# Evidence scores of a one-core transformer kernel as three float32r products, and an earlier place for two weight cuts

## The chip, the core and the metric

The kernel runs on one core of a Trainium2 chip: TensorE (PE, the matrix engine), VectorE (DVE), ScalarE (ACT), GpSimd (POOL), and the queue of SyncE (SP) that issues most transfers. The metric is the device time of one execution in microseconds (us), lower is better. All arithmetic must keep float32 accuracy, so a product is either a float32 matmul or a sum of float32r matmuls over operands that are cut into a high part (the value rounded to float32r) and a low part (the rest).

## What is computed

Four layers follow each other on x, 2048 tokens of 256 features, with a context of 1601 tokens. Layers 0, 1 and 3 are attentions with 16 heads of 16 features and feed-forward blocks. The change lies in layer 2, which has one wide attention over the context ("evidence") and a mixture of three experts:

```python
nx = _layer_norm(x, ln_gamma, ln_beta)
q = nx @ Wq
k = prototype_bank @ Wk          # the 1601 context tokens
v = prototype_bank @ Wv
scores = jnp.einsum('bth,bph->btp', q, k) * H ** (-0.5)      # H = 256
weights = jax.nn.softmax(scores, axis=-1)
evidence = jnp.einsum('btp,bph->bth', weights, v)
combined = jnp.concatenate([nx, evidence, anchor], axis=-1)
router_probs = jax.nn.softmax(combined @ router_W + router_b, axis=-1)
h = jax.nn.silu(jnp.einsum('btc,ecr->bter', combined, e_w1) + e_b1)
expert_out = jnp.einsum('bter,erh->bteh', h, e_w2) + e_b2
routed = jnp.sum(expert_out * router_probs[..., None], axis=-2)
g = jax.nn.sigmoid(jax.nn.silu(combined @ gate_w1 + gate_b1) @ gate_w2 + gate_b2)
return x + g * (routed @ out_w + out_b)
```

## The kernel before

The program is a row of phases. Each phase is a block in which every engine has its own written instruction order, joined by semaphores, and no engine enters the next block before all have left the last one. Layer 2 is made of these phases:

- `qkv` with `norm_phase` and `projection_phase`: the norm, then TensorE makes jobs of two contraction halves each (`feature_jobs`: keys and queries of 512 or 65 columns, `token_jobs`: values). In `take_feature` (L539) VectorE copies a job's result from one of four PSUM buffers into `q2T` or `k2T`. TensorE may start job i when job i-4 has been taken.
- `evidence_phase` (from 2543.5 us in the trace): 16 tiles t of 128 queries. `score(t)` (L1252) makes 128 x 1601 scores in four PSUM banks, as key blocks of 512, 512, 512 and 65 columns with KD = 2 contraction halves each, in float32. VectorE takes the maximum (L1301) and scales it (L1303), ScalarE takes the exponential with its sum (L1327), VectorE the reciprocal (L1305) and the normalised row (L1307). `turn(t)` (L1263) transposes the tile in 13 pieces on TensorE, in groups of four that ScalarE saves (L1319) through two buffers. `weigh` (L1276) multiplies the turned probabilities of four tiles by the values, in quarters that are spread over the steps. TensorE's order is score(t), a quarter of weigh if t is at least 5, turn(t-1). score(t) waits until the exponential of t-1 has read the banks. ScalarE's order is exponential of t, save of t-1.
- `fold_phase` (from 2783.4 us): TensorE makes the router's logits (L1397, 3 columns for each product), waits for the loads and for `b2bc` (L1447, VectorE), and multiplies the second expert weights by the output weights (L1407); ScalarE (L1425) and VectorE (L1463) take the results as high and low parts. Beside it the first expert weights and the gate weights are cut in two: `cut(n)` is a ScalarE copy of the high part (L1414) and a VectorE subtraction for the low part (L1438). Cuts 0 to 2 (gate 1, gate 2, expert 0) stand ahead of the folded weights, cuts 3 and 4 (experts 1 and 2) behind them. The float32 sources wait in a staging tile `w1_stage` and in the memory of `ctxT`, whose content is kept aside in DRAM. ScalarE's last instruction is the router's exponential, VectorE's last ones are its sum, reciprocal and product.
- `expert_phase` (from about 2833 us): it first cuts x in two (L1586 on ScalarE, L1614 on VectorE), then TensorE runs float32r products in threes (L1559, L1572).

Of the kernel before, what the change touches and what calls it, by code (L numbers as in the profile page):

```python
# [13 lines left out]
P = 128  # L14
# [11 lines left out]
NE = 3  # L26
# [426 lines left out]
def projection_phase(nc, m, nload, feature_jobs, token_jobs, rope, operands=None):  # L453
# [14 lines left out]
    with ExitStack() as ctx:  # L468
# [11 lines left out]
        stored = len(split) > 0  # L480

        @block.sync
        def _(sp):
# [111 lines left out]
        def _(act):  # L595
# [6 lines left out]

            lag = 2 if rope else 0
# [15 lines left out]
    for s in (s_pr, s_tk):  # L619
        s.advance(NJ)  # L620
    if rope:
        for s in (s_rot, s_rv, s_f2, s_d):
            s.advance(NF)
# [588 lines left out]
def evidence_phase(nc, m, d, qT, kT, evT, stage):  # L1212
# [3 lines left out]
        "av_done", "acc_saved"))  # L1216
    GROUPS = [(g, min(g + 4, NC2)) for g in range(0, NC2, 4)]
    NGR = len(GROUPS)
    SC = 1.0 / D ** 0.5
    with ExitStack() as ctx:  # L1220
# [3 lines left out]
        probsT = sb("probsT", [P, 2, NC2, CH])  # L1224
        mx = sb("mx", [P, NT])
# [10 lines left out]
        @block.sync  # L1236
        def _(sp):
            a, _, gate1, gate2 = stage
# [52 lines left out]
        def _(dve):  # L1291
# [19 lines left out]
        def _(act):  # L1311
# [10 lines left out]

            for t in range(NT + 1):
                if t < NT:
# [8 lines left out]
    for s in (s_sc, s_mx, s_nb, s_e, s_rd, s_pn):  # L1333
# [8 lines left out]
def fold_phase(nc, m, d, nxT, evT, weights, b2o, prob, stage):  # L1342
# [6 lines left out]
    s_sa, s_sb, s_wh, s_wl = (m.sig[n] for n in ("stage_a", "stage_b", "w1_high", "w1_low"))  # L1349
# [3 lines left out]
    a, b, gate1, gate2 = stage  # L1353
    cuts = [(gate1, gw1r), (gate2, gw2r)] + [((a, b, a)[e], [t[:, e] for t in w1r]) for e in range(NE)]
    with ExitStack() as ctx:
# [7 lines left out]
        ones = sb("ones", [P, P])  # L1363
        logit = sb("logit", [P, NT, NE])
# [8 lines left out]
        def _(sp):  # L1373
# [37 lines left out]
        def _(act):  # L1411
# [4 lines left out]
            act.wait_ge(s_sb.sem, s_sb.at(32))  # L1416
            cut(0)
            cut(1)
            act.wait_ge(s_sa.sem, s_sa.at(16))
            cut(2)  # L1420
            for i in range(NE * (RT + 1)):
# [4 lines left out]
            act.wait_ge(s_sb.sem, s_sb.at(48))  # L1426
            cut(3)
            act.wait_ge(s_sa.sem, s_sa.at(32))
            cut(4)
            act.wait_ge(s_rs.sem, s_rs.at(1))  # L1430
            nc.scalar.activation(rexp[:, :, :], logit[:, :, :], ACT.Exp).then_inc(s_re.sem, 1)

        @block.vector
        def _(dve):
# [6 lines left out]
            for n in range(3):  # L1441
# [26 lines left out]
            cut(3)  # L1468
# [12 lines left out]
    s_sb.advance(48)  # L1481
    s_sa.advance(32)
    for s in (s_wh, s_wl):
# [12 lines left out]
def expert_stage(m, spare):  # L1496
# [4 lines left out]
    blocks = lambda t, k, n: t[:, 0:k * n].rearrange("p (k n) -> p k n", k=k)  # L1501
    gate2 = spare[:, KC * D:KC * D + KD * D].rearrange("p (k n) -> p k n", k=KD)
    return blocks(flat, KC, RH), blocks(spare, KC, RH), blocks(spare, KC, D), gate2
# [191 lines left out]
r_shifted r_exp r_sum r_recip r_probs gate_ready gate_biased gate_open y_summed y_taken router_in stage_a stage_b ctx_back  # L1695
# [3 lines left out]
def build(nc, d, out):  # L1699
# [11 lines left out]
    with ExitStack() as ctx:  # L1711
# [33 lines left out]
        def feature(w, wcol, src, n_src, bias, parts, keep=None):  # L1745

            jobs = []
            for c0 in range(0, n_src, CH):
                n = min(CH, n_src - c0)
                for f in range(KD):  # L1750
# [3 lines left out]
                    kept = None if keep is None else keep[:, f, c0:c0 + n]  # L1754
                    jobs.append((lhs, rhs, n, None if bias is None else bias + f, store, kept, c0))
# [28 lines left out]
        def qkv(norm, q, k, v, rope, k_src, nk, operands, more_loads=(), keep=None):  # L1784

            with ExitStack() as cx:
# [15 lines left out]
                if not store and v[2] is not None:  # L1802
# [3 lines left out]
                             None if store else keep[1])  # L1806
# [22 lines left out]
        with ExitStack() as l2:  # L1829
            stage = expert_stage(m, l2.enter_context(nc.sbuf_tensor("w1_stage", [P, 2 * KD * RH], F32)))  # L1830
            with ExitStack() as cx:
                m.v = cx.enter_context(nc.sbuf_tensor("v_sb", [P, NT, D], F32))
                q2T = cx.enter_context(nc.sbuf_tensor("q2T", [P, KD, T], F32))
                k2T = cx.enter_context(nc.sbuf_tensor("k2T", [P, KD, NS2], F32))
# [73 lines left out]
```

## Time and profile before

| | |
|---|---|
| runs (three) | 4793.4, 4797.61 (median), 4798.31 us |
| the profiled execution | 4791.8 us, of which the span from first to last instruction is 4790.0 us |
| mean granted clock of TensorE | 0.93 |
| evidence stage | 2543.5 to 2783.4 us |
| fold stage | 2783.4 us to the first expert product at 2834.5 us |

The profile is one execution, read by the trace of each engine. A timeline row has the start in us from the span's start, the length, the engine, the line, the operation, the tiles (output before the arrow), the shape and how many like instructions were merged; in brackets is the idle time before it and who ended it. A float32 matmul is recorded as two matmuls with a weight load each, a float32r matmul as one. The ends of matmuls are modelled and overlap the next start, so the distance between starts is the better measure. The granted clock is 1.00 at 2.4 GHz and 0.50 at 1.2 GHz.

### The profile page before, as it was taken

How to read it: one execution, taken by the hardware profiler on the slowest of the kernel's cores; microseconds unless marked ns; L12 is line 12 of the kernel's file. 1: busy time of each engine (PE TensorE's matmuls, PEld its weight loads, DVE VectorE, ACT ScalarE, POOL GpSimd, SP SyncE). 2: the span in 40 equal slices, each digit the busy share in tenths (PEclk: the TensorE clock that was granted, in tenths of full speed). 3: DMA queues.
4: the chain of work that ended last, by engine and by line, in shares of the span. 5: the costliest groups of instructions: out<-in, count | busy, mean ns of one | idle time of the engine just before them, and what ended most of it. 6: DMA issues, size and time to landing. Idle time of an engine off the chain costs nothing. (4 is left out here: it accounts for less than half of the span.)

```text
span 4790.0 us, 61907 instructions
## 1 busy us (share of the span) xinstructions
PE 4383.2 (92%) x24152; PEld 2138.9 (45%) x24152; DVE 3458.6 (72%) x6168; ACT 2669.2 (56%) x3084; POOL 172.4 (4%) x180
## 2 busy tenths in 40 slices
PE   5899999889999897999988989879999997999998
PEld 3333333444444473444444478733333343444447
DVE  5699999568988655888852224558999954888864
ACT  2277777517777631777751224316777761677764
POOL 0000000000000011000010000010000011000002
PEclk9599999969999995999998989959999996999999
DMA  6400000150000005000000010160000006000001
GB/s 172 78 12 12 8 12 8 33 112 12 12 15 12 22 25 103 12 15 12 12 11 29 0 36 1 37 110 8 12 12 9 11 19 126 10 13 12 15 5 37
DMA packets 80678, 144.89 MB, mean 30 GB/s; under 512 B 16721, under 2 KB 34706, under 8 KB 77983
## 3 DMA queue, kind: packets, MB, share of 16 engines
q1 hardware_dynamic: 72084, 121.49, 10.0%
q10 hardware_dynamic: 8302, 19.44, 2.6%
q8 instruction: 191, 3.13, 0.3%
q14 instruction: 101, 0.83, 0.1%
HBM read 96.61 MB, written 44.27 MB: 29 GB/s over the span
## 5 line engine op out<-in xcount | busy, mean ns | idle before, releaser
L856 DVE TENSOR_REDUCE at_mpart<-at_mxp 128x1 f32<-128x512 f32 x4352 | 2716.0, 683 | 355.3 <-PE at_mxp L739 355.1
L828 ACT ACTIVATE at_probs<-at_scores 128x1024 f32<-128x1024 f32 (+1 forms) x2272 | 2197.9, 1021 | 810.5 <-PE at_scores L753 802.9
L739 PE MATMUL at_mxp<-kst,qst 49*128 49x512 f32 x4352 | 1782.6, 473 | 158.3 <-PEq L468 87.9
L739 PEld LDWEIGHTS at_mxp<-kst,qst 49*128 49x128 f32 x4352 | 750.8, 195 | 1481.5 <-DVE at_mpart L856 1250.1
L764 PE MATMUL at_acc<-at_probs,at_vst 128*32 128x512 f32 (+1 forms) x9088 | 1222.3, 610 | 2.8 <-ACT at_probs L828 2.5
L753 PE MATMUL at_scores<-qst,kst 51*128 51x512 f32 (+1 forms) x4544 | 1121.0, 431 | 14.3 <-ACT at_probs L828 14.3
L753 PEld LDWEIGHTS at_scores<-qst,kst 51*128 51x128 f32 (+1 forms) x4544 | 546.2, 186 | 172.0 <-ACT at_probs L828 111.1
L764 PEld LDWEIGHTS at_acc<-at_probs,at_vst 128*32 128x32 f32 (+1 forms) x9088 | 179.4, 108 | 275.9 <-issue 262.9
L997 DVE RECIPROCAL op_rd<-op_po 128x16 f32<-128x16 f32 x80 | 18.7, 234 | 195.6 <-PE op_po L950 195.3
L820 ACT COPY at_vst<-at_scores 128x256 f32<-128x256 f32 (+1 forms) x71 | 26.4, 372 | 230.2 <-PE at_scores L772 230.2
L510 PE MATMUL pj_ps<-attn,w 128*128 128x512 f32 x256 | 125.0, 632 | 27.3 <-DVE attn L541 22.8
L743 PEld LDWEIGHTS at_mxp<-kst,qst 49*128 49x128 f32 x768 | 106.7, 199 | 75.3 <-DVE at_mpart L859 37.7
L1665 DVE TENSOR_TENSOR ex_hid_low<-ctxT,ex_hid_high 128x512 fp32r<-128x512 f32 x56 | 38.7, 691 | 139.4 <-ACT ex_hid_high L1600 139.4
L1161 DVE TENSOR_TENSOR ff_hid_low<-ff_hid,ff_hid_high 128x512 fp32r<-128x512 f32 x64 | 47.6, 745 | 101.8 <-ACT ff_hid_high L1148 101.7
L743 PE MATMUL at_mxp<-kst,qst 49*128 49x66 f32 x768 | 117.1, 284 | 3.7
L1301 DVE TENSOR_REDUCE ev_mx<-ev_ps 128x1 f32<-128x1601 f32 x16 | 29.2, 1825 | 120.9 <-PE ev_ps L1252 120.9
L1596 ACT ACTIVATE ctxT<-ex_pu,mod 128x512 f32<-128x512 f32 x56 | 38.5, 688 | 139.9 <-PE ex_pu L1559 121.5
L387 POOL TENSOR_SCALAR nm_xn<-x_sb,x_mean_var,nm_rstd 128x256 f32<-128x256 f32 x32 | 41.9, 1318 | 1919.6 <-DVE nm_rstd L368 1919.6
L859 DVE TENSOR_REDUCE at_mpart<-at_mxp 128x4 f32<-128x264 f32 x192 | 78.3, 428 | 44.3 <-PE at_mxp L743 44.3
L1252 PE MATMUL ev_ps<-k2T,q2T 128*128 128x512 f32 (+1 forms) x256 | 101.5, 553 | 4.6 <-ACT ev_probs L1327 3.8
L601 ACT CAST pj_parts<-attn 128x512 fp32r<-128x512 f32 (+1 forms) x48 | 27.9, 587 | 135.3 <-DMA k_parts<-pj_parts 81.7
L1141 ACT ACTIVATE ff_hid<-ff_pu,mod 128x512 f32<-128x512 f32 x64 | 44.2, 690 | 103.2 <-PE ff_pu L1100 103.1
(216 smaller groups left out, 3570.7 us busy)
## 6 DMA issues: line engine op xcount, KB each, us to landing
qst<-q_parts SPq DMA_DIRECT2D x450, 64.0 KB, 2.3
q_parts<-pj_parts SPq DMA_DIRECT2D x40, 512.0 KB, 3.6
k_parts<-pj_parts SPq DMA_DIRECT2D x34, 512.0 KB, 10.3
kst<-k_parts ACTq DMA_DIRECT2D x36, 200.1 KB, 12.5
kst<-k_parts SPq DMA_DIRECT2D x36, 200.1 KB, 11.6
kst<-k_parts ACTq DMA_DIRECT2D x24, 256.0 KB, 15.7
kst<-k_parts SPq DMA_DIRECT2D x24, 256.0 KB, 14.8
qst<-m_scratch SPq DMA_DIRECT2D x160, 8.0 KB
```

The source lines that it names most:

```text
L387: nc.gpsimd.tensor_scalar(xn[:, t, :], m.x[:, t, :], m.x_mean_var[:, t, 0:1], rstd[:, t:t + 1], ALU.subtract, ALU.mult).then_inc(s_np.sem, 1)
L510: last = pe.matmul(ps[:, i % 4, 0:n], w[k], x[k], start=(k == 0), stop=(k == KD - 1))
L739: last = pe.matmul(mxp[:, n % 3, 0:width], qst[rows, u % QRING, i, qt * P:(qt + 1) * P], kst[rows, g, i, key:key + width], start=True, sto ...
L743: last = pe.matmul(mxp[:, n % 3, t * rest:(t + 1) * rest], qst[rows, u % QRING, i, t * P:(t + 1) * P], kst[rows, g, i, rest_key:nk], start ...
L753: return pe.matmul(scores[0:r, j, :], kst[rows, U % NG, j // 2, s * P:s * P + r], qst[rows, U % QRING, j // 2, :], start=True, stop=True)
L764: last = pe.matmul(acc[32 * j:32 * j + 2 * DH, :], vst[0:r, s, g * HG + j, :], probs[0:r, G % 2, j, :], start=(s == 0), stop=(s == KT - 1))
L828: nc.scalar.activation(probs[0:r, G % 2, 2 * half:2 * half + 2, :], scores[0:r, 2 * half:2 * half + 2, :], ACT.Exp, scale=1.0 / DH ** 0.5) ...
L856: nc.vector.reduce_max(mpart[:, u % 2, e, i * QT + qt, part:part + 1], mxp[:, n % 3, 0:whole[part][1]], AX).then_inc(s_mt.sem, 1)
L859: nc.vector.reduce_max(mpart[:, u % 2, e, i * QT:(i + 1) * QT, part], mxp[:, n % 3, 0:QT * rest].rearrange("p (t n) -> p t n", n=rest), AX ...
L1141: nc.scalar.activation(hid[:, i % RG, :], pu[:, i % RU, :], ACT.Gelu, bias=cols(m.mod, b1_col + f)).then_inc(s_g.sem, 1)
L1161: nc.vector.tensor_tensor(hr[1][:, i % RG, :], hid[:, i % RG, :], hr[0][:, i % RG, :].bitcast(F32), ALU.subtract).then_inc(s_hl.sem, 1)
L1252: last = pe.matmul(ps[:, b, 0:n], qT[:, k, t * P:(t + 1) * P], kT[:, k, b * CH:b * CH + n], start=(k == 0), stop=(k == KD - 1))
```

## The change

The scores become three float32r products for each float32 one: high q x high k, high q x low k, low q x high k (the product of the low parts is left out). For that the keys leave the projection in two parts (ScalarE copies the high one, VectorE subtracts), padded from 1601 to 1602 columns, and the queries are cut tile by tile in the evidence stage, one tile ahead, in two buffers. In the fold stage the staging tile is gone: expert 0 and gate 1 are staged in `ctxT` during the evidence stage, gate 2 and expert 1 are loaded by the fold stage itself into tiles of their own, expert 2 goes where expert 0 was. Cuts 0 to 3 (expert 0, gate 1, gate 2, expert 1) stand ahead of the folded weights, cut 4 (expert 2) behind, and the router's exponential ahead of them.

```diff
@@ projection_phase
+        paired = [f for f in range(NF) if isinstance(feature_jobs[f][5], tuple)]
+        @block.gpsimd
+        def _(pool):
+            if paired:
+                for t in m.k2:
+                    nc.gpsimd.memset(t[:, :, NS2:NS2 + NS2 % 2].bitcast(F32), 0.0)
 # take_feature, VectorE:
+            if f in paired:
+                high, low = kept
+                engine.wait_ge(s_p1.sem, s_p1.at(paired.index(f) + 1))
+                nc.vector.tensor_tensor(low, ps[:, f % 4, 0:n], high.bitcast(F32), ALU.subtract).then_inc(s_tk.sem, 1)
+                return
 # ScalarE:
+            for i, f in enumerate(paired):
+                act.wait_ge(s_pr.sem, s_pr.at(f + 1))
+                nc.scalar.copy(feature_jobs[f][5][0], ps[:, f % 4, 0:feature_jobs[f][2]]).then_inc(s_p1.sem, 1)
@@ evidence_phase
+    PASSES = ((0, 0), (0, 1), (1, 0))
+        q2 = [sb(n, [P, 2, KD, P], F32R) for n in ("q_high", "q_low")]
 # SyncE:
-            for dst, src in ((gate1, d["L2_xcond_gate_w1"][0:2 * D, :]), (gate2, d["L2_xcond_gate_w2"])):
-                sp.dma_start(dst[:, :, :], src.rearrange("(k p) n -> p k n", p=P)).then_inc(s_sb.sem, 16)
             sp.wait_ge(s_out.sem, s_out.at(16))
-            sp.dma_start(a[:, :, :], stage_source(d, 0)).then_inc(s_sa.sem, 16)
+            sp.dma_start(first[:, :, :], stage_source(d, 0)).then_inc(s_sa.sem, 16)
+            sp.dma_start(gate1[:, :, :], d["L2_xcond_gate_w1"][0:2 * D, :].rearrange("(k p) n -> p k n", p=P)
+                         ).then_inc(s_sb.sem, 16)
 # TensorE, score(t):
                 pe.wait_ge(s_e.sem, s_e.at(t))
+                pe.wait_ge(s_ql.sem, s_ql.at(t + 1))
                 for b in range(4):
-                    n = min(CH, NS2 - b * CH)
+                    n = min(CH, NS2 + NS2 % 2 - b * CH)
                     for k in range(KD):
-                        last = pe.matmul(ps[:, b, 0:n], qT[:, k, t * P:(t + 1) * P], kT[:, k, b * CH:b * CH + n],
-                                         start=(k == 0), stop=(k == KD - 1))
+                        for x, y in PASSES:
+                            last = pe.matmul(ps[:, b, 0:n], q2[x][:, t % 2, k, :], k2[y][:, k, b * CH:b * CH + n],
+                                             start=(i == 0), stop=(i == 3 * KD - 1))
+                            i += 1
 # VectorE, ahead of the maximum of tile t (ScalarE's cut_q, a copy, stands ahead of the exponential):
+            def cut_q(t):
+                dve.wait_ge(s_qh.sem, s_qh.at(t + 1))
+                nc.vector.tensor_tensor(q2[1][:, t % 2, :, :], qT[:, :, t * P:(t + 1) * P],
+                                        q2[0][:, t % 2, :, :].bitcast(F32), ALU.subtract).then_inc(s_ql.sem, 1)
+            cut_q(0)
+                if t + 1 < NT:
+                    cut_q(t + 1)
@@ fold_phase
+        second = sb("second", [P, KC, RH])
+        gate2 = sb("gate2", [P, KD, D])
 # SyncE, behind its other loads:
-            sp.wait_ge(s_wl.sem, s_wl.at(2))
-            sp.dma_start(b[:, :, :], stage_source(d, 1)).then_inc(s_sb.sem, 16)
-            sp.wait_ge(s_wl.sem, s_wl.at(3))
-            sp.dma_start(a[:, :, :], stage_source(d, 2)).then_inc(s_sa.sem, 16)
+            sp.dma_start(gate2[:, :, :], d["L2_xcond_gate_w2"].rearrange("(k p) n -> p k n", p=P)
+                         ).then_inc(s_sc.sem, 16)
+            sp.dma_start(second[:, :, :], stage_source(d, 1)).then_inc(s_sd.sem, 16)
+            sp.wait_ge(s_wl.sem, s_wl.at(1))
+            sp.dma_start(first[:, :, :], stage_source(d, 2)).then_inc(s_sa.sem, 16)
 # ScalarE: cut(0) to cut(3), each behind the wait for its load, then
+            act.wait_ge(s_rs.sem, s_rs.at(1))
+            nc.scalar.activation(rexp[:, :, :], logit[:, :, :], ACT.Exp).then_inc(s_re.sem, 1)
             for i in range(NE * (RT + 1)):
                 ...
-            act.wait_ge(s_sb.sem, s_sb.at(48))
-            cut(3)
             act.wait_ge(s_sa.sem, s_sa.at(32))
             cut(4)
-            act.wait_ge(s_rs.sem, s_rs.at(1))
-            nc.scalar.activation(rexp[:, :, :], logit[:, :, :], ACT.Exp).then_inc(s_re.sem, 1)
 # VectorE:
-            for n in range(3):
+            for n in range(4):
                 cut(n)
...
-            cut(3)
             cut(4)
```

## Rows read from the trace of the kernel before

**Rows 1.** The page: span, and each engine's busy us, share and instructions

```profile
span 4790.0 us, 61907 instructions
PE 4383.2 (92%) x24152; PEld 2138.9 (45%) x24152; DVE 3458.6 (72%) x6168; ACT 2669.2 (56%) x3084; POOL 172.4 (4%) x180
```

**Rows 2.** Stretches: length, busy us of PE, PEld, DVE, ACT, POOL, clock, DMA

```profile
2543.50:2612.80 69.30, 51.80 (x148) 27.03 (x149) 15.99 (x20) 16.54 (x27) 0.00 (x0) 0.80 0.15 51
2612.80:2783.40 170.60, 166.03 (x526) 82.67 (x525) 40.42 (x52) 40.36 (x70) 0.02 (x1) 1.00 0.00 0
```

**Rows 3.** Timeline of TensorE, early tiles of the evidence stage

```profile
2553.09 8.49 PE L1252 MATMUL ev_ps<-k2T,q2T 128*128 128x512 f32 x16 [3.83 <-ACT ev_probs L1327]
...
2565.89 1.33 PE L1263 MATMUL ev_pt<-ident_sb,ev_probs 128*128 128x128 f32 x5 [3.42 <-ACT ev_probsT L1319]
...
2604.84 8.14 PE L1252 MATMUL ev_ps<-k2T,q2T 128*128 128x512 f32 x16
```

**Rows 4.** Timeline of VectorE and ScalarE, the first tile of the stage

```profile
2549.31 1.83 DVE L1301 TENSOR_REDUCE ev_mx<-ev_ps 128x1 f32<-128x1601 f32 x1 [6.14 <-PE ev_ps L1252]
...
2543.51 1.28 ACT L1327 ACT_TABLE_LOAD   x1 [38.28 <-PEq L468]
2551.36 1.60 ACT L1327 ACTIVATE ev_probs<-ev_ps,ev_nb 128x1601 f32<-128x1601 f32 x1 [6.56 <-DVE ev_nb L1303]
```

**Rows 5.** Timeline of TensorE, a late tile: score and the weigh behind it

```profile
2738.33 5.71 PE L1252 MATMUL ev_ps<-k2T,q2T 128*128 128x512 f32 x16
2743.87 5.37 PE L1276 MATMUL ev_po<-ev_probsT,v_sb 128*128 128x512 f32 x12
```

**Rows 6.** Timeline of all engines, the fold stage and the next stage's start

```profile
2785.68 26.09 PE L1397 MATMUL fo_pr<-ew_rw,attn 128*128 128x3 f32 x128 [3.31 <-DMA ew_rw<-in_L_xcond_router_W]
...
2794.61 1.27 DVE L1447 TENSOR_SCALAR fo_b2bc<-fo_ones,fo_b 128x128 f32<-128x128 f32 x6 [5.25 <-DMA ew_gb<-in_L_xcond_gate_b]
...
2813.73 0.37 ACT L1425 CAST ew_w_high<-fo_ps 128x256 fp32r<-128x256 f32 x1 [26.69 <-PE fo_ps L1407]
...
2825.70 1.90 ACT L1414 CAST ew_w_high<-w_stage 128x2048 fp32r<-128x2048 f32 x1
...
2827.63 2.29 DVE L1438 TENSOR_TENSOR ew_w_low<-w_stage,ew_w_high 128x2048 fp32r<-128x2048 f32 x1 [0.91 <-ACT ew_w_high L1414]
...
2829.84 2.28 DVE L1438 TENSOR_TENSOR ew_w_low<-ctxT,ew_w_high 128x2048 fp32r<-128x2048 f32 x1
...
2832.56 0.21 DVE L1475 TENSOR_TENSOR r_prob<-fo_rexp,fo_rmax 128x48 f32<-128x48 f32 x1
2833.04 2.18 ACT L1586 CAST ex_x_high<-attn 128x512 fp32r<-128x512 f32 x4 [3.51 <-PEq L1355]
...
2834.53 0.76 PE L1559 MATMUL ex_pu<-ex_x_high,ew_gw_high 128*128 128x512 f32 x1 [8.28 <-DVE ex_x_low L1614]
```

**Rows 7.** Timeline of TensorE in the expert stage: float32r products at both clock levels

```profile
2835.09 0.63 PE L1559 MATMUL ex_pu<-ex_x_high,ew_gw_low 128*128 128x512 f32 x1
2835.52 0.63 PE L1559 MATMUL ex_pu<-ex_x_low,ew_gw_high 128*128 128x512 f32 x1
...
2841.92 0.39 PE L1559 MATMUL ex_pu<-ex_x_high,ew_w_high 128*128 128x512 f32 x1
...
2844.64 0.28 PE L1572 MATMUL ex_py<-ew_gw_high,ex_hid_high 128*128 128x256 f32 x1
```

**Rows 8.** Weight loads of 66-column products: four in a timeline; their group on the page

```profile
1478.72 0.52 PEld L743 LDWEIGHTS at_mxp<-kst,qst 49*128 49x128 f32 x4 [0.52 <-DVE at_mpart L856]
...
L743 PEld LDWEIGHTS at_mxp<-kst,qst 49*128 49x128 f32 x768 | 106.7, 199 | 75.3 <-DVE at_mpart L859 37.7
```

**Rows 9.** A stretch of an early score (columns as in rows 2)

```profile
2603.00:2609.00 6.00, 5.28 (x10) 2.81 (x11) 1.22 (x2) 1.90 (x6) 0.00 (x0) 0.50 0.00 0
```

**Rows 10.** Timeline of VectorE, the projection: one take of keys

```profile
2520.78 0.69 DVE L539 COPY k2T<-pj_ps 128x512 f32<-128x512 f32 x1 [1.02 <-PE pj_ps L510]
```

**Rows 11.** Transfers from 2780 to 2826 us in 40 slices: GB/s

```profile
GB/s 0 0 0 9 57 376 406 344 374 150 296 374 399 404 362 98 36 0 0 0 0 0 0 0 0 0 0 0 0 0 0 0 0 0 0 0 0 0 0 0
```

More of the change, by code:

```diff
@@ L1208, in ffn_phase, with evidence_phase @@
         m.sig["x_stats"].advance(NT)
-def evidence_phase(nc, m, d, qT, kT, evT, stage):
+def evidence_phase(nc, m, d, qT, k2, evT, stage):
     s_sc, s_mx, s_nb, s_e, s_rd, s_pn, s_tr, s_ts, s_ev, s_es = (m.sig[n] for n in (
@@ L1321, in save_turned, with cut_q @@
                                    ).then_inc(s_ts.sem, 1)
+            def cut_q(t):
+                nc.scalar.copy(q2[0][:, t % 2, :, :], qT[:, :, t * P:(t + 1) * P]).then_inc(s_qh.sem, 1)
+            cut_q(0)
             for t in range(NT + 1):
+                if t + 1 < NT:
+                    cut_q(t + 1)
                 if t < NT:
@@ L1332, in evidence_phase @@
     s_out.advance(16)
-    for s in (s_sc, s_mx, s_nb, s_e, s_rd, s_pn):
+    for s in (s_sc, s_mx, s_nb, s_e, s_rd, s_pn, s_qh, s_ql):
         s.advance(NT)
@@ L1348, in fold_phase @@
         "router_in", "r_ready", "r_logits", "r_max", "r_shifted", "r_exp", "r_sum", "r_recip"))
-    s_sa, s_sb, s_wh, s_wl = (m.sig[n] for n in ("stage_a", "stage_b", "w1_high", "w1_low"))
+    s_sa, s_sb, s_sc, s_sd, s_wh, s_wl = (m.sig[n] for n in (
+        "stage_a", "stage_b", "stage_c", "stage_d", "w1_high", "w1_low"))
     w1r, gw1r, gw2r, gb2, rw, w2r = weights
@@ L1352, in fold_phase @@
     KC = 2 * KD
-    a, b, gate1, gate2 = stage
-    cuts = [(gate1, gw1r), (gate2, gw2r)] + [((a, b, a)[e], [t[:, e] for t in w1r]) for e in range(NE)]
+    first, gate1 = stage
     with ExitStack() as ctx:
@@ L1363, in fold_phase @@
         ones = sb("ones", [P, P])
+        second = sb("second", [P, KC, RH])
+        gate2 = sb("gate2", [P, KD, D])
+        cuts = [(first, [t[:, 0] for t in w1r]), (gate1, gw1r), (gate2, gw2r), (second, [t[:, 1] for t in w1r]),
+                (first, [t[:, 2] for t in w1r])]
         logit = sb("logit", [P, NT, NE])
@@ L1480, in fold_phase @@
     s_hi.advance(NE * RT)
-    s_sb.advance(48)
     s_sa.advance(32)
+    for s in (s_sb, s_sc, s_sd):
+        s.advance(16)
     for s in (s_wh, s_wl):
@@ L1743, in build, with feature @@
         setup_phase(nc, m, d)
-        def feature(w, wcol, src, n_src, bias, parts, keep=None):
+        def feature(w, wcol, src, n_src, bias, parts, keep=None, keep2=None):
             jobs = []
@@ L1754, in feature @@
                     kept = None if keep is None else keep[:, f, c0:c0 + n]
+                    if keep2 is not None:
+                        kept = tuple(t[:, f, c0:c0 + n] for t in keep2)
                     jobs.append((lhs, rhs, n, None if bias is None else bias + f, store, kept, c0))
@@ L1827, in build @@
         until_l1.close()
[L1829 to L1834, printed above, removed]
-                qkv((1e-5, c["ln2g"], c["ln2b"]), ("L2_xcond_Wq", 0, None), ("L2_xcond_Wk", 0, None),
-                    ("L2_xcond_Wv", 0, None), False, m.ctxT, NS2, None, keep=(q2T, k2T))
-                evidence_phase(nc, m, d, q2T, k2T, evT, stage)
-            with ExitStack() as cx:
-                weights = expert_weights(nc, cx)
-                b2o = cx.enter_context(nc.sbuf_tensor("b2o", [P, NE, D], F32))
-                prob = cx.enter_context(nc.sbuf_tensor("r_prob", [P, NT, NE], F32))
-                fold_phase(nc, m, d, hT, evT, weights, b2o, prob, stage)
-                expert_phase(nc, m, hT, evT, weights, b2o, prob)
+        stage = expert_stage(m)
+        with ExitStack() as cx:
+            m.v = cx.enter_context(nc.sbuf_tensor("v_sb", [P, NT, D], F32))
+            q2T = cx.enter_context(nc.sbuf_tensor("q2T", [P, KD, T], F32))
+            k2 = [cx.enter_context(nc.sbuf_tensor(n, [P, KD, NS2 + NS2 % 2], F32R)) for n in ("k2_high", "k2_low")]
+            m.k2 = k2
+            qkv((1e-5, c["ln2g"], c["ln2b"]), ("L2_xcond_Wq", 0, None), ("L2_xcond_Wk", 0, None),
+                ("L2_xcond_Wv", 0, None), False, m.ctxT, NS2, None, keep=(q2T, k2))
+            evidence_phase(nc, m, d, q2T, k2, evT, stage)
+        with ExitStack() as cx:
+            weights = expert_weights(nc, cx)
+            b2o = cx.enter_context(nc.sbuf_tensor("b2o", [P, NE, D], F32))
+            prob = cx.enter_context(nc.sbuf_tensor("r_prob", [P, NT, NE], F32))
+            fold_phase(nc, m, d, hT, evT, weights, b2o, prob, stage)
+            expert_phase(nc, m, hT, evT, weights, b2o, prob)
         attend(False, (1e-6, c["l3"] + 2, c["l3"]), ("L3_xcond_qkv_w", 0, c["l3q"]), ("L3_xcond_qkv_w", D, c["l3k"]),
```

24 lines of the change are left out of this document (15 added, 9 removed).

## The prediction

> **What bounds the kernel now.** I read the page first: TensorE is busy 92% of the 4790.0 us span, VectorE 72%, ScalarE 56% [rows 1]. That average says little about one stage, so the next view is busy time by stretch. The diff touches three stretches: the end of the projections of layer 2, the evidence stage (from 2543.5 us), and the fold stage (2783.4 to 2834.5 us). The evidence stage has two halves [rows 2]: in the first 69.3 us TensorE is busy 51.80 us at a mean granted clock of 0.80, in the next 170.6 us it is busy 166.03 us at 1.00. The timeline of TensorE shows why. While there is nothing to weigh (tiles t = 0 to 4), a score block of 16 records is followed by a first turn, an idle of 3.42 us that ScalarE's save of the turned probabilities ends, a second turn, and the next score [rows 3]. That idle holds the softmax chain: maximum 1.83 us, exponential 1.60 and a few short steps [rows 4]. From t = 5 on a weigh block of 5.4 us or more lies behind each score, and the same chain (3.83 us of idle between the first two scores [rows 3]) is over before the turn asks for it: TensorE goes from one block into the next [rows 5]. So in both halves the score block lies on the path, and what it loses the stage loses, as long as nothing else becomes late. The fold stage is bound by TensorE (router logits 26.09 us, then the folded weights) up to 2826.3 us, and then by a tail of weight cuts on ScalarE and VectorE up to the expert stage's first product at 2834.53 us [rows 6].
>
> **Part 1, the score products.** A tile's score was 3 key blocks of 512 and one of 65 columns, 2 contraction halves each: 8 float32 products, which the trace records as 16, two for each: 12 long and 4 short ones [rows 3]. From the score's first record to the weigh behind it is 2743.87 - 2738.33 = 5.54 us at full clock [rows 5]. The new tile has 3 x 2 x 3 = 18 float32r products of 512 columns and 6 of 66. The long form stands in the expert stage, same rows, columns and own weights each: twelve of them from 2841.92 to 2844.64 us, so 2.72/12 = 0.227 us each [rows 7]. For the short form the nearest row is the maximum pass of the attention: four products of 66 columns with 128 weight columns, whose four weight loads last 0.52 us from the first start to the last end, one of them 0.20 us, so their starts lie (0.52 - 0.20)/3 = 0.11 us apart [rows 8]; it has 49 rows instead of 128. The lower end is half of that, 0.055 us, should only the streaming count; the upper is twice it, 0.22. I take 0.11, since it was measured on the form. New score: 18 x 0.227 + 6 x 0.11 = 4.09 + 0.66 = 4.75 us, 0.79 us less, 16 tiles: **-12.6 us** (-17.9 with the lower end, -2.0 with the upper). All of it counts: for t = 5 to 15 TensorE never waits, and for t = 0 to 4 the next score starts a fixed chain after the last one ends.
>
> The Trainium skill ("TensorE: Matmul & The Clock Gate", section "Back-to-back issue gap") gives N/2.4 + 2.5 ns, 216 ns for 512 columns, for products alone. The trace has 227 with a weight load each; by the page's figure the new score would be 4.55 us and this term -15.8 us. I go by the row.
>
> **The clock in the first six tiles.** Score blocks 1 to 5 last from 8.49 us (the first of the five) to 8.14 us (the last), 38.7 us together [rows 3], where five at full clock would be 5 x 5.71 = 28.6 [rows 5]: 10.1 us go to stretches at the 1.2 GHz level that follow the idle times, as from 2603 to 2609 us, where the granted clock is 0.50 [rows 9]. The idle times stay as long as they are, so I let the low stretches stay as long too, and the loss with them: 0. If they shrank with the block it would be 10.1 x 0.79/5.54 = 1.4 us less; that they grow is a rival.
>
> **Part 2, keys in two parts.** Each of the 8 key jobs of the projection gets a ScalarE copy to the high part and a VectorE subtraction where a VectorE copy of 0.692 us stood. ScalarE was idle there for 38.28 us [rows 4], and its cast of this shape takes 2.18/4 = 0.55 us [rows 6]; the subtraction reads as much as the copy. A job's copy of 0.69 us comes after 1.02 us of idle on VectorE, so jobs are 1.71 us apart [rows 10], and four PSUM buffers stand between, so TensorE does not wait: 0. Behind VectorE's new wait for ScalarE only later takes are queued, and after the last key job four query jobs and 13 value jobs still follow. Without that cover it would be about 0.6 us a job, 5 us. The memset of the two pad columns on GpSimd is one element a row, at the start: 0.
>
> **Part 3, queries in two parts.** A tile gets a ScalarE copy and a VectorE subtraction of 128 x 256, priced at 0.37 us by the cast of 256 columns in the fold stage [rows 6] and at about as much, 0.4 us, for the subtraction. For tile t+1 they stand ahead of the exponential and the maximum of tile t, in the idle that these engines have during every score (6.56 us and 6.14 us at the least [rows 4]); with a 4.75 us score there is still room for 0.8 us, and the two buffers come free with the exponential that score t+1 waits for anyway. What is queued behind them (maximum, exponential) is not ready by then: 0. Only tile 0 has nothing ahead of it. TensorE started 0.05 us into the stage; now it waits for a copy, a subtraction and two handovers. The expert stage's start is the same chain on 512 columns, 2833.04 to 2834.53 us = 1.49 us [rows 6]; less 0.18 and 0.20 us for the narrower operations it is 1.1: **+1.1 us**. The table load of 1.28 us [rows 4] comes after the first copies and ends long before the first exponential.
>
> **Part 4, the fold stage.** Before, cuts 0 to 2 ran early, cuts 3 and 4 after the folded weights: ScalarE 1.90 us each from 2825.70 us, VectorE 2.29 and 2.28 us, the second low part ending at 2832.12, then 0.65 us more until the router's shares are done, then the next stage [rows 6]. Now only cut 4 is left at the end: ScalarE starts it at the same point, 1.90 us, and VectorE's 2.29 us end about 2829.9: **-2.2 us**. The exponential of the router, moved ahead of the folded weights, stands in the wait for the first of them (26.69 us [rows 6]). SP's queue: gate2 (256 KB) and the second block (1024 KB) go out behind the 2.1 MB already there (3 x 512, 256 and 2 x 128 KB); before, 4.24 MB in all were in by about 2799 us mostly at 296 to 406 GB/s [rows 11], and the new order brings them at that rate too. So cut 3, behind 2.1 + 1.3 MB of the 4.2, has its data by about 2797 us, its 1.90 + 2.29 us and the 1.27 us of the bias broadcast, which TensorE's second loop waits for, are over by about 2803 us, 8 us before the router ends at 2811.8 us. If that cover were gone each late us would cost one. I bound the term between -4.2 and +1 us: the clock is low when the expert stage starts (products 0.43 us apart [rows 7]), and a shorter idle before it could save about 2 us of that or nothing. The load of gate 1, now behind expert 0's in the evidence stage, has over 200 us of cover.
>
> **Sum.** -12.6 + 0 + 0 + 1.1 - 2.2 = -13.7 us. The profiled execution took 4791.8 us (span 4790.0 and 1.8 around it), so 4778.1; the median of the runs shown is 4797.6, 5.8 us more, so I forecast **4783.9 us**, 0.29% less.
>
> **Rivals.** (a) *The clock takes the gain back.* A shorter score behind an unchanged idle leaves TensorE busy for a smaller share of the first tiles (6.44 of 9.86 us instead of 7.23 of 10.65). Should scores 1 to 5 then run wholly at the low level, where a long product takes 0.43 us [rows 7] and a short one 0.22 (twice 0.11), each takes 9.0 us: 45 us against 23.8 at full clock, 21.3 lost instead of 10.1, and 11.2 us come back: 4795.1 us. For it: the low stretches already follow these idles. Against: the idle itself does not grow. The Trainium skill (same page, section "HAM oscillation — how this bites in real kernels") describes just this, bursts between waits that start slow each time; by that rule, the trace agrees: 0.50 was granted behind an idle of 3.42 us.
> (b) *Slower: weight loads come out from under the products.* 24 loads a tile instead of 16; hidden in the expert rows. Should a 512-column product take 0.227 plus half a load's spacing and more, the break-even is at (5.54 - 0.66)/18 = 0.27 us; with a load of 0.11 us fully exposed it is 0.337, the score 6.73 us, 16 x 1.19 = +19.0, sum +17.9: 4815.5 us. Against it stand the rows of the same form.
> (c) *The products do not get cheaper* (edit without effect, short pieces at 0.22 us and more): -2.0 + 1.1 - 2.2, 4794.5 us.
> (d) *More than the sum*: short pieces at 0.055 us and low stretches that shrink: -13.7 - 5.3 - 1.4, 4777.2 us.
>
> **How the numbers follow.** Forecast 0.70, (a) 0.14, (b) 0.04, (c) 0.04, (d) 0.08. About 0.2% (9.6 us, below 4788.0) is what a measurement of this kernel can tell from no change. The forecast's own spread is some 4 us (fold term, router clock, start), so about 0.07 of its 0.70 falls above that bound; with (d) faster has 0.71, same has (a), (c) and the 0.07, 0.25, slower 0.04. Range: from (d) with a little of the fold term, 4775, up to (a), 4795.1, rounded to 4796.
>
> **What would show it.** Score blocks of about 4.75 us at full clock in tiles 5 to 15, with TensorE going straight into the weigh; 18 + 6 records a tile; the same idle of 3.4 us in the early tiles and about 10 us lost to the clock; first score about 1 us into the stage; one pair of cuts after the folded weights and the expert stage about 49 us after the fold began. Wrong if long products start over 0.25 us apart, if TensorE shows a wait on the low part of the queries, or if the second loop of the fold waits for the bias broadcast.

## The result and the profile after

| | before | changed |
|---|---|---|
| first comparison, 8 runs each | 4792.43 us | 4772.64 us, ratio 0.9959 [0.9949, 0.9969] |
| second, 35 and 12 runs | 4788.67 us | 4776.31 us, ratio 0.9973 [0.9963, 0.9982] |
| third, 11 and 7 runs | 4787.62 us | 4777.10 us, ratio 0.9973 [0.9962, 0.9984] |
| profiled execution | 4791.8 us | 4772.67 us |

The change is faster, by 0.27 to 0.41%. The forecast was 4783.9 us and -13.7 us; the first comparison gave 4772.6 us, 2.4 us below the range, and -19.8 us. The two later ones gave -12.4 and -10.5 us between medians, -13 us by their ratios.

The page of the changed kernel, first and second line (answering to [rows 1]):

```profile
span 4770.9 us, 62223 instructions
PE 4371.0 (92%) x24280; PEld 2164.4 (45%) x24280; DVE 3462.7 (73%) x6184; ACT 2677.7 (56%) x3108; POOL 172.0 (4%) x182
```

Busy time by stretch (columns as in [rows 2]): tiles 0 to 4 and tile 5's score, the rest of the evidence stage, the fold stage.

```profile
2541.00:2603.50 62.50, 45.19 (x196) 37.42 (x196) 18.20 (x26) 17.77 (x32) 0.00 (x0) 0.81 0.14 49
2603.50:2766.80 163.30, 158.88 (x606) 96.37 (x605) 44.26 (x61) 43.11 (x79) 0.00 (x0) 1.00 0.00 1
2766.80:2816.90 50.10, 41.99 (x188) 39.71 (x188) 18.24 (x34) 13.32 (x21) 0.20 (x1) 0.69 0.27 90
```

Against [rows 2] the first stretch lost 6.8 us and the second 7.3. A late tile's score in the timeline of TensorE (answering to [rows 5]): the first two long products, the last long one, all six short ones, and the weigh.

```profile
2722.53 0.47 PE L1275 MATMUL ev_ps<-k_high,ev_q_high 128*128 128x512 f32 x1
2722.84 0.39 PE L1275 MATMUL ev_ps<-k_low,ev_q_high 128*128 128x512 f32 x1
...
2726.57 0.40 PE L1275 MATMUL ev_ps<-k_high,ev_q_low 128*128 128x512 f32 x1
2726.80 0.20 PE L1275 MATMUL ev_ps<-k_high,ev_q_high 128*128 128x66 f32 x1
2726.83 0.28 PE L1275 MATMUL ev_ps<-k_low,ev_q_high 128*128 128x66 f32 x1
2726.94 0.28 PE L1275 MATMUL ev_ps<-k_high,ev_q_low 128*128 128x66 f32 x1
2727.05 0.28 PE L1275 MATMUL ev_ps<-k_high,ev_q_high 128*128 128x66 f32 x1
2727.16 0.28 PE L1275 MATMUL ev_ps<-k_low,ev_q_high 128*128 128x66 f32 x1
2727.28 0.28 PE L1275 MATMUL ev_ps<-k_high,ev_q_low 128*128 128x66 f32 x1
2727.39 1.10 PE L1300 MATMUL ev_po<-ev_probsT,v_sb 128*128 128x512 f32 x2
```

From 2722.53 to 2727.39 the score takes 4.86 us: 0.31 for the first product, 0.233 for each of the 17 others, and 0.59 for the six short ones, of which the first costs 0.03 and each other 0.11. There is no idle, and the weigh follows at once. The weight loads show why the first is cheap: it is the load of the first short product that runs under the last long one, and from there on the loads start 0.11 us apart and each product starts 0.03 us behind its own load.

```profile
2726.57 0.19 PEld L1275 LDWEIGHTS ev_ps<-k_high,ev_q_high 128*128 128x128 f32 x1
2726.80 0.19 PEld L1275 LDWEIGHTS ev_ps<-k_low,ev_q_high 128*128 128x128 f32 x1
2726.91 0.19 PEld L1275 LDWEIGHTS ev_ps<-k_high,ev_q_low 128*128 128x128 f32 x1
```

The start of the stage, ScalarE, VectorE and TensorE in their timelines (answering to [rows 4]), and an early turn (answering to [rows 3]):

```profile
2539.99 0.71 ACT L1356 CAST ev_q_high<-q2T 128x256 fp32r<-128x256 f32 x2 [18.55 <-PEq L468]
2540.71 1.28 ACT L1365 ACT_TABLE_LOAD   x1
...
2540.42 0.76 DVE L1322 TENSOR_TENSOR ev_q_low<-q2T,ev_q_high 128x256 fp32r<-128x256 f32 x2 [0.73 <-ACT ev_q_high L1356]
...
2540.99 0.47 PE L1275 MATMUL ev_ps<-k_high,ev_q_high 128*128 128x512 f32 x1 [1.76 <-DVE ev_q_low L1322]
...
2560.74 1.33 PE L1287 MATMUL ev_pt<-ident_sb,ev_probs 128*128 128x128 f32 x5 [3.38 <-ACT ev_probsT L1351]
```

TensorE waits 1.76 us for the low part of the first queries, where it waited 0.78 us for the block's start before: +0.98 us. The idle of an early turn is 3.38 us, as it was (3.42).

The tail of the fold stage (answering to [rows 6]): the router, the last bias product, the one cut that is left, and the expert stage's start.

```profile
2768.87 27.47 PE L1440 MATMUL fo_pr<-ew_rw,attn 128*128 128x3 f32 x128 [2.95 <-DMA ew_rw<-in_L_xcond_router_W]
...
2785.41 1.26 DVE L1491 TENSOR_SCALAR fo_b2bc<-fo_ones,fo_b 128x128 f32<-128x128 f32 x6
...
2810.30 1.90 ACT L1457 CAST ew_w_high<-ctxT 128x2048 fp32r<-128x2048 f32 x1
...
2812.24 2.29 DVE L1482 TENSOR_TENSOR ew_w_low<-ctxT,ew_w_high 128x2048 fp32r<-128x2048 f32 x1 [0.92 <-ACT ew_w_high L1457]
...
2816.93 0.77 PE L1602 MATMUL ex_pu<-ex_x_high,ew_gw_high 128*128 128x512 f32 x1 [6.08 <-DVE ex_x_low L1657]
```

TensorE's idle ahead of the expert stage fell from 8.28 to 6.08 us, which is the 2.2 us of the forecast. The bias broadcast was over 9.5 us before the router's end, so the longer list of early cuts held up nothing. The router itself took 27.47 instead of 26.09 us. The stretches of the fold stage (columns as in [rows 2]) show where its clock is low and where it is up again: in the kernel before, in e3 (the fold part alone, told below), in e1 (the kernel before again) and in the changed kernel.

```profile
2785.70:2814.50 28.80, 28.80 (x135) 28.26 (x136) 5.42 (x13) 1.71 (x2) 0.00 (x0) 0.53 0.41 145
2814.50:2831.60 17.10, 11.75 (x55) 10.01 (x53) 9.97 (x17) 7.83 (x14) 0.00 (x0) 1.00 0.00 0
...
2788.70:2816.00 27.30, 27.30 (x123) 26.76 (x124) 6.86 (x14) 3.13 (x4) 0.00 (x0) 0.50 0.40 141
...
2787.50:2818.20 30.70, 30.70 (x132) 29.53 (x132) 5.05 (x13) 1.25 (x4) 0.00 (x0) 0.50 0.37 122
...
2768.90:2799.20 30.30, 30.30 (x135) 29.76 (x136) 8.60 (x14) 4.02 (x5) 0.00 (x0) 0.50 0.42 146
2799.20:2816.20 17.00, 11.66 (x54) 9.92 (x53) 8.91 (x19) 6.64 (x14) 0.00 (x0) 1.00 0.00 0
```

The low stretch that starts near the router's start lasts 27.3 us in the kernel before and in e3, and 30.7 us in e1 and in all profiles of the changed kernel.

**The stages side by side.** The table gives, from the timelines, the distance between the first TensorE instructions of two neighbouring stages in us, for the profiled execution of each kernel. The kernels e1 to e4 and e9 are told below.

| stage | before | e1 (before again) | e3 (fold only) | changed | e2 (again) | e9 (again) | e4 (cut late) |
|---|---|---|---|---|---|---|---|
| up to the evidence stage | 2543.5 | 2544.3 | 2544.4 | 2541.0 | 2545.1 | 2543.8 | 2547.8 |
| of this, projection of layer 2 | 37.17 | 37.17 | 37.17 | 38.15 | 38.15 | 38.14 | 38.15 |
| evidence | 242.2 | 241.8 | 242.8 | 227.9 | 228.9 | 229.3 | 227.8 |
| fold | 48.9 | 50.5 | 46.6 | 48.1 | 48.1 | 48.1 | 50.3 |
| expert | 251.2 | 251.9 | 252.2 | 252.3 | 250.7 | 250.7 | 251.3 |
| behind | 1704.3 | 1700.6 | 1698.0 | 1701.7 | 1699.6 | 1706.8 | 1699.9 |

### The profile page after: what moved, and what is told of

It is laid out like the page before. It is cut to its first block and busy times, and to the rows that moved or that the text cites. A ratio compares the mean times of both kernels' runs of the same rounds, so it can differ in the third digit from the quotient of the medians.

```text
span 4770.9 us, 62223 instructions
## 1 busy us (share of the span) xinstructions
PE 4371.0 (92%) x24280; PEld 2164.4 (45%) x24280; DVE 3462.7 (73%) x6184; ACT 2677.7 (56%) x3108; POOL 172.0 (4%) x182
## 5 line engine op out<-in xcount | busy, mean ns | idle before, releaser
L583 DVE TENSOR_TENSOR pj_parts<-attn,pj_parts 128x512 fp32r<-128x512 f32 (+1 forms) x48 | 31.0, 646 | 88.3 <-ACT pj_parts L613 88.1
L517 PEld LDWEIGHTS pj_ps<-attn,w 128*128 128x128 f32 x256 | 51.8, 207 | 91.0 <-issue 60.4
```

The costliest lines, as they stand in the source:

```text
L517: last = pe.matmul(ps[:, i % 4, 0:n], w[k], x[k], start=(k == 0), stop=(k == KD - 1))
```

## The experiments

At the start the open question was the 6 us between forecast and first comparison. In the first pair of profiles the touched stages hold 0.98 - 14.3 - 0.8 = -14.1 us of the -19.1; the rest stands in stages whose instructions the change leaves as they were (-2.6 us in the attention of layer 1 alone, from 625.3 to 622.7). Theory A says that this is scatter, theory B that it came with the change by a way that the sum doesn't have.

**e1 and e2: both kernels again.** The kernels are unchanged.

> The kernel before once more, unchanged, against itself: what two runs of the same program differ by, in time and stage by stage. Theory A (the 5 us that the changed kernel's profile gained in stages that the change does not touch are scatter): ratio 1.000 +- 0.002, and the stages outside layer 2 move by up to 3 us each, up or down, against the first profile. Theory B (they came with the change, through tile addresses or the like): the stages outside layer 2 repeat within 0.5 us.

> The changed kernel once more. Both theories: ratio about 0.996. A: its stages outside layer 2 scatter as much as those of the kernel before, and do not repeat the -2.6 us in the attention of layer 1; evidence stage again about 226.8 us long, within 3 us (one low-clock stretch of 3.4 us more or fewer costs 1.7). B: the same -2.6 us there and -2 us behind layer 2 come back.

Measured: the kernel before against itself 0.9999 [0.9990, 1.0008], 4790.43 us in 12 runs; the changed kernel 0.9973. The attention of layer 1 took 625.1 us in e1 and 626.5 us in e2, where the changed kernel had 622.7 us in its first profile: the -2.6 us did not come back. Over all columns of the table the part ahead of the evidence stage lies between 2541.0 and 2547.8 us and the part behind the experts between 1698.0 and 1706.8, with no order by kernel. A stands, B falls. The evidence stage repeats within 1.4 us.

**e3: the fold part alone.** Scores, keys and queries are as before, the fold stage and its loads are the new ones.

```diff
-            k2 = [cx.enter_context(nc.sbuf_tensor(n, [P, KD, NS2 + NS2 % 2], F32R)) for n in ("k2_high", "k2_low")]
+            k2 = cx.enter_context(nc.sbuf_tensor("k2T", [P, KD, NS2], F32))
# evidence_phase: the float32 score, no cut_q
```

> Scores as float32 products as before, keys and queries uncut, with the new order and the new staging of the fold stage. By my sum: the stretch from the last folded weight to the first expert product 2.2 us shorter than before (8.2 to 6.1 us), evidence stage 240 us as before, time about -2 us, ratio 0.9995. The rival, that freeing the staging tile or the early loads do more than that: -5 us or more, 0.999 or less.

Measured: 0.9995 [0.9985, 1.0004], 4787.03 us. Fold stage 46.6 us against 48.9 and 50.5 in the two profiles of before. The time agrees with -2 us and cannot exclude 0. The interval's low end is -7 us, so on time alone it cannot exclude the rival either, but none of the stages that the edit touches has a gain of 5 us (the part behind the experts is 2.6 to 6.3 us shorter, in instructions that the edit leaves as they were).

**e4: the fold part undone.** Cut 3 and the exponential of the router go back behind the folded weights, all else as in the changed kernel.

```diff
-            act.wait_ge(s_sd.sem, s_sd.at(16))
-            cut(3)
-            act.wait_ge(s_rs.sem, s_rs.at(1))
-            nc.scalar.activation(rexp[:, :, :], logit[:, :, :], ACT.Exp).then_inc(s_re.sem, 1)
             for i in range(NE * (RT + 1)):
                 ...
+            act.wait_ge(s_sd.sem, s_sd.at(16))
+            cut(3)
             act.wait_ge(s_sa.sem, s_sa.at(32))
             cut(4)
+            act.wait_ge(s_rs.sem, s_rs.at(1))
+            nc.scalar.activation(rexp[:, :, :], logit[:, :, :], ACT.Exp).then_inc(s_re.sem, 1)
```

> The changed kernel, but cut 3 and the router's exponential go back behind the folded weights (loads and staging stay new). By my sum: the stretch from the last folded weight to the first expert product is 8.2 us again, evidence stage as in the changed kernel, so 2.2 us slower than the changed kernel, ratio about 0.9965. Rival (the clock when the expert stage starts takes back or adds to that): 0 or 4 us slower than the changed kernel.

Measured: 0.9980 [0.9971, 0.9989], 4780.51 us, 4.2 us above e2's median with intervals that overlap. The fold stage is 50.3 us, 2.2 us longer than in all three profiles of the changed kernel. In its timeline both cuts stand behind the folded weights:

```profile
2817.09 1.90 ACT L1457 CAST ew_w_high<-fo_second 128x2048 fp32r<-128x2048 f32 x1
...
2818.89 1.90 ACT L1457 CAST ew_w_high<-ctxT 128x2048 fp32r<-128x2048 f32 x1
```

TensorE's idle ahead of the expert stage is 8.28 us again. So the place of the one cut and of the exponential is worth 2.2 us (the edit moves both), and the stages of e3 and e4 show that the two parts of the change add up: about -2 us for the fold and -12 for the rest. The fold part's size comes out where low stretches of equal length are compared: 48.9 against 46.6 us (before and e3, 27.3 us low), 50.5 and 50.3 against 48.1 us (e1, e4 and the changed kernel, 30.7 us low). A stretch that is 3.4 us longer makes the stage 1.5 to 1.7 us longer, whatever the order of the cuts.

**e5: the idle times of the early tiles filled.** Throw-away products in TensorE's idle times, into a bank that nothing uses until tile 5.

```diff
+            def fill(n):
+                for _ in range(n):
+                    pe.matmul(po[:, 0, :], k2[0][:, 0, 0:P], k2[0][:, 0, 0:CH], start=True, stop=True)
# turn(t), for t < 4, ahead of the third group:        fill(13)
# behind score(0):                                     fill(15)
```

> The changed kernel, with products whose result is thrown away put into TensorE's idle times of tiles 0 to 4: 15 float32r products of 512 columns behind the first score, 13 between the two halves of the turns 0 to 3, into a PSUM bank that nothing else uses yet (13 x 0.2325 = 3.0 us into an idle of 3.4). The output is unchanged. Theory A (the low-clock stretches of the early tiles come from the idle times): scores 1 to 5 take 4.85 us each instead of 5.75 to 7.0, granted clock 1.00 through the stage, evidence stage 228.2 to about 220.5 us. Theory B (the low clock there has another cause, the turns' short products or the exchange with ScalarE): stretches stay, evidence stage 228 us or more, since a throw-away product at the low level takes twice its time and holds up the turn.

Measured: 0.9960 [0.9948, 0.9972], 4771.07 us in 5 runs; the interval overlaps that of the changed kernel, so the stage has to decide. The evidence stage took 218.6 us, 10.1 us less than the mean of the three profiles of the changed kernel (228.7). All scores take 4.84 to 4.87 us. The stretches, then an early cycle:

```profile
2548.00:2601.30 53.30, 51.40 (x264) 41.88 (x264) 18.18 (x26) 17.75 (x32) 0.00 (x0) 1.00 0.16 57
2601.30:2766.50 165.20, 158.82 (x606) 96.24 (x605) 44.26 (x61) 44.95 (x81) 0.20 (x1) 1.00 0.01 1
```

```profile
2561.67 1.09 PE L1293 MATMUL ev_pt<-ident_sb,ev_probs 128*128 128x128 f32 x8
2562.52 3.24 PE L1282 MATMUL ev_po<-k_high 128*128 128x512 f32 x13
2566.14 0.82 PE L1293 MATMUL ev_pt<-ident_sb,ev_probs 128*128 128x128 f32 x5 [0.39 <-ACT ev_probsT L1359]
...
2571.57 1.09 PE L1293 MATMUL ev_pt<-ident_sb,ev_probs 128*128 128x128 f32 x8
```

The granted clock is 1.00 where it was 0.81, and no low stretch is left in the stage. Theory A holds: with the same wait for ScalarE, only filled with work of no use, the clock stays at 2.4 GHz. The cycle is 9.90 us. The gain is more than the score blocks had lost (7.7 us in the first profile of the changed kernel), since the five transposes behind the wait ran at the low level too. Before the next score starts they take 0.98 us in the changed kernel (2560.74 to 2561.72 us) and 0.59 in e5 (2566.14 to 2566.73), and that four times: 1.6 us. Together 9.3 us, and 227.9 - 218.6 is 9.3.

**e6: the short block in float32.** The last 65 columns as two float32 products from uncut keys and queries.

```diff
+                    if n < CH:
+                        for k in range(KD):
+                            last = pe.matmul(ps[:, b, 0:n], qT[:, k, t * P:(t + 1) * P], m.k_tail[:, k, 0:n],
+                                             start=(k == 0), stop=(k == KD - 1))
+                        continue
# the projection keeps the last 65 key columns uncut in k_tail, and the pad columns go
```

> The changed kernel, with the last key block (65 columns) as two float32 products again, from keys and queries that stay uncut there; the pad columns go. Each of the six short float32r products costs 0.11 us, the time of a weight load; a float32 pair was 0.39 us for the whole block. If weight loads are what short products pay: score 4.85 to 4.57 us, evidence stage -4.4 us, 223.8 us, ratio about 0.996. If the short products were hidden or the change of operand kind between blocks costs something: no change in the score, 4.85 us or more.

Measured: 0.9969 [0.9957, 0.9981], 4774.56 us. The evidence stage took 224.5 us and a late score 4.67 us. The timeline has the block as four records in one row:

```profile
2657.47 0.40 PE L1274 MATMUL ev_ps<-k_high,ev_q_low 128*128 128x512 f32 x1
2657.70 0.56 PE L1268 MATMUL ev_ps<-k_tail,q2T 128*128 128x65 f32 x4
2658.10 5.37 PE L1299 MATMUL ev_po<-ev_probsT,v_sb 128*128 128x512 f32 x12
```

From 2657.70 to 2658.10 are 0.40 us, against 0.59. The loads of short products are what they pay, and four of them instead of six is a gain; it is 0.19 us a tile and not 0.27, because the first of the six had cost only 0.03. Times 16 that is 3.0 of the 4.2 us that the stage lost against the mean; the other 1.2 us are within what the stage differs by between two profiles of one kernel.

**e7: a fourth product in the first six tiles.** The product of the low parts is added for t < 6.

```diff
-                        for x, y in PASSES:
+                        for x, y in PASSES + ((1, 1),) * (t < 6):
# and the flag of the block's last product with it
```

> The changed kernel with a fourth product (low x low) for tiles 0 to 5: their blocks take 4.85 + 6 x 0.2325 + 2 x 0.11 = 6.47 us at full clock, longer than the 5.54 us of the kernel before. If the low stretches have a length that the idle times set and not the block: loss of scores 1 to 5 to the clock 7.5 to 10 us as in all runs so far (27.3 or 23.9 us of low clock), evidence stage about 228.2 + 9.7 = 238 us. If the loss grows with the block: over 11 us lost, 240 us or more. If a longer block keeps the clock up: under 6 us lost, 235 us.

Measured (one run): 4786.98 us, evidence stage 238.6 us, scores 2 to 5 of 8.32, 8.28, 8.22 and 8.22 us. The stretch of the early tiles:

```profile
2546.00:2622.00 76.00, 57.41 (x248) 47.17 (x249) 19.96 (x28) 18.77 (x34) 0.00 (x0) 0.80 0.12 43
```

The first score shows the full-clock price of the block, 6.46 us. Scores 1 to 5 lost 8.8 us to the clock, with 30.7 us of low stretches. The same reckoning gives 7.7, 8.9, 9.5 and 7.7 us for the changed kernel, e2, e9 and e4 (23.9 us of low stretches in the first and the last, 27.3 in the other two), and 10.2, 9.9 and 10.6 us for before, e1 and e3 (27.3 each). So the loss does not grow with the block's length; that is the first of this run's three expectations. The length of the low stretches is not the full answer either: the float32 blocks of 5.54 us lost more than the float32r blocks of 4.85 and of 6.46 us, by 0.4 us at the least. What differs is how much of the low time falls on scores and how much on turns and waits: 10.2 us lost at half speed are 20.4 of the 27.3 us, 8.8 us are 17.6 of the 30.7. Why it falls so is open.

**e8: e5 and e6 together.**

> Both edits together: the throw-away products of the early tiles and the float32 pair for the last key block. If the two effects are independent: evidence stage 228.2 - 7.7 - 4.4 = 216 us, 12 us less than the changed kernel, ratio about 0.994 against the kernel before.

Measured: 0.9945 [0.9932, 0.9957], 4762.81 us in 6 runs, evidence stage 215.3 us: 13.4 us less than the changed kernel's mean, where the two alone gave 10.1 and 4.2. They are nearly independent. It is the fastest kernel here, and its interval ends below that of the changed kernel's repeats.

**e9: the changed kernel a third time.**

> The changed kernel a third time, to settle how large the gain is: two comparisons so far gave 0.9959 and 0.9973. If the sum of the stages that the change touches is all there is (project +1.0, evidence -14.0, fold -1.5 us, together -14.5): ratio 0.997. If something beyond them gains 5 us: 0.996.

Measured: 0.9973 [0.9962, 0.9984]. Two of three comparisons agree, and their -13 us is what the touched stages hold: with means over the three profiles of the changed kernel and the two of before, +0.98 - 13.3 - 1.6 = -13.9 us. The 0.9959 of the first comparison stands apart. Its interval doesn't hold 0.9973, but the intervals overlap (0.9963 to 0.9969). Either the scatter from one comparison to the next is wider than the interval of one, or the gain was larger on the chip of the first one: the two repeats ran on two different chips, and nothing here tells the two apart.

**e10 and e11: wide products between the router's narrow ones.** Of the fold stage's terms only the router's length had moved the wrong way (27.47 against 26.09 us), with the clock at 1.2 GHz for nearly all of it. One (e10) or two (e11) throw-away products of 512 columns behind each tile's eight records:

```diff
# fill is a tile of 512 float32r columns, written by ScalarE at the stage's start
+                for _ in range(1):                     # 2 in e11
+                    pe.matmul(ps[:, 3, :], fill[:, 0:P], fill[:, :], start=True, stop=True)
```

> The changed kernel, with one wide float32r product of 512 columns, whose result is thrown away, behind the 8 records of each of the router's 16 tiles. At full clock the router would then take 16 x (8 x 0.109 + 0.23) = 17.6 us instead of 27.5. Theory A (narrow products let the clock fall, however busy the engine is, and one wide one in nine does not change that): clock 0.50 as before and the router longer, 16 x (8 x 0.213 + 0.43) = 34 us. Theory B (a fifth of the time in wide products is enough): clock up, router about 18 us, fold stage 9 us shorter.

> As the one before, with two wide products behind each router tile. Full clock: 16 x (0.87 + 0.46) = 21.3 us, fold stage 6 us shorter than in the changed kernel; low clock: 41 us and the fold stage 13 us longer. [...]

Measured (one run each): 4777.44 and 4790.0 us; fold stage 55.0 and 61.7 us against 48.1. One run's time says little here, the stage decides. The router's stretch in the changed kernel, in e10 and in e11:

```profile
2768.90:2796.30 27.40, 27.40 (x129) 27.40 (x129) 7.56 (x10) 3.40 (x3) 0.00 (x0) 0.50 0.46 162
```

```profile
2766.70:2800.70 34.00, 33.99 (x144) 32.54 (x145) 7.67 (x11) 4.02 (x4) 0.00 (x0) 0.50 0.38 131
```

```profile
2776.30:2817.00 40.70, 40.70 (x160) 37.71 (x161) 7.97 (x12) 3.87 (x4) 0.00 (x0) 0.50 0.30 110
```

TensorE is busy without a gap in all three, and 0.50 is granted in all three. Theory A holds for both amounts as far as the clock staying down goes: a busy engine is not enough, and some wide products among narrow ones cost their full low-clock price. That narrow products let it fall is not shown by the changed kernel, where it is down before the first of them. The router before had 0.53 because the clock fell 1.5 us after its start (2787.2 us), in the changed kernel 0.4 us ahead of it (2768.5 us), in the idle before the router: the 1.4 us are a matter of where the fall lies against the start. This repeats: the router took 26.09, 26.27 and 26.14 us in before, e1 and e3, and 27.47 us in the changed kernel, e2, e9 and e4. In e6 and e7, whose routers are the same and whose evidence stages have other lengths, it took 26.64 and 26.54. So the longer router goes with the length of the evidence stage, and is more than scatter.

## Why the prediction failed where it did

**The step that failed is the one from the sum to the time.** Of the 11.3 us between the forecast of 4783.9 and the measured 4772.6 us, 5.2 are the baseline. I took the median of the three runs shown, 4797.61 us, as the kernel's time and so put the whole forecast 5.8 us above the profiled execution's sum of 4778.1. Over more runs the kernel before has medians of 4792.4, 4788.7, 4790.3 and 4787.6 us, and 35 runs of it spread from 4779.6 to 4799.8. The three shown lay near the upper end. The sum on the profiled execution, 4778.1 us, is 1 to 2 us from the changed kernel's second and third medians (4776.3 and 4777.1).

**The range had no term for scatter.** It was built from the bounds of the costs alone. The e1 comparison and the table show that two executions of the same program differ by several us in stages that nobody touched, and that the median of a few runs moves by about 5 us. With that term the lower end would have been near 4770 us, and the first comparison's 4772.6 inside it. The other 6.1 of the 11.3 us, by which the first comparison's gain of 19.8 exceeds the forecast 13.7, are not explained by any part of the change: in its own pair of profiles 5 of the 19.1 us lie in stages that the change leaves alone, and in e2 and e9 the gain is 13 us. Scatter is the likely reading; that the first chip gave more is not excluded.

**The mechanism was right, and the sum came out right in part by luck.** Forecast -13.7 us; the touched stages hold -13.9 us, and two of three comparisons give -13. But the score term was 1.6 us too large and the fold 0.6, and against them stand 0.7 us of turns that I had not counted, 1.4 of clock that I had put at 0, and 0.1 at the start. Step by step:

- *Score products*, -12.6: the block took 4.86 us, not 4.75. The long products lie 0.233 us apart (0.227 in the expert stage [rows 7]) and the first takes 0.31, together 4.27 instead of 4.09 us; the six short ones took 0.59 instead of 0.66. 16 x 0.69 = -11.0 us. The Trainium skill's figure for products alone ("TensorE: Matmul & The Clock Gate", section "Back-to-back issue gap"), 216 ns, by which the score was estimated at 4.55 us, was further off.
- *Turns.* A term that I did not have: from the turn to the next score it takes 1.87 us instead of 1.93 in the late tiles, -0.7 us over 11 tiles. Why is open.
- *The clock*, 0: a gain of about 1.4 us (10.05 lost on average before and in e1, 8.7 in the changed kernel, e2 and e9), which is the other bound that I gave; single profiles lie between 7.7 and 9.5. Rival (a) did not occur. Its mechanism is real all the same: e5 shows that the low clock comes with the idle times. What failed in it is its price, that a shorter block would be worse.
- *Keys in two parts*, 0: the projection's jobs kept their pace; 37.17 to 38.15 us is wholly the later first score.
- *Queries in two parts*, +1.1: +0.98 us, once, and 0 in the other tiles.
- *Fold*, -2.2: the tail is 2.2 us shorter (8.28 to 6.08 us of idle; e4 gives 2.2 back). The low stretch over the router and the first folded weights takes 1.4 us of it in the first pair of profiles (-0.8), and 0.6 in the mean (-1.6). I had this clock among the spread, with no term of its own.
- Rival (b), weight loads coming out from under the long products, did not occur: 0.233 us is far under its 0.27. Rival (c) did not either. Of rival (d) the clock half came, 1.4 us; its short products at 0.055 us did not (0.59 us for six).

## What to carry to other kernels

Three float32r products in place of one float32 product gained 18% at 512 columns (0.70 against 0.86 us) and lost on the short piece (0.59 against 0.40 us), where each product pays a weight load of 0.11 us: leave such a rest block in float32. Where TensorE waits 3 to 4 us in every step for the other engines, as here, try useless products in the wait: they brought back the time that the following work had lost at the low clock. Here they fitted into the wait; what longer ones cost was not run. When two profiles of a stage differ, compare the lengths of their low-clock stretches first: most of the fold part's 2.2 us was hidden behind one that was 3.4 us longer. Before a forecast of 0.3%, look at how far the runs of the kernel before lie apart, and put that spread into the range and the baseline.

## What the runs showed of the hardware that was not expected

- Filling 67 throw-away products into the first five waits took 10.1 us off a 228.7 us stage (e5); the low clock costs more than the score blocks show.
- Continuous narrow products (3 columns, 27.4 us without a gap) ran at 0.50 to the end, and two products of 512 columns behind each eight of them did not change it (e11: 40.7 us at 0.50).
- The first short product behind a long one cost 0.03 us, the following 0.11 each: its load was made under the long product (loads from 2726.57 us on).
- Score blocks of float32 lost more to the clock (9.9 to 10.6 us) than float32r blocks both shorter (7.7 to 9.5 us) and longer (8.8 us). That is open.
